# Summing over d on TensorE for the first piece of tiles 0, 1 and 14, and a new order of relus, copies and selects

## The diff under test

Tiles 0, 1 and 14 write the products of their first piece with d outermost, and PE sums them over d into the place of the transposed sums. DVE reduces only their second piece, and does not overwrite the products until PE has read them. `select(tile + 1)` stands behind the multiplies of every tile, where it stood ahead of them from tile 1 on. ACT spreads the last tile behind the layers of half 6. In the last tile PE runs the first layer of tile 14 ahead of the sum of the first quarter, ACT copies that sum after tile 14's layers, DVE makes half of the last relus, and the last second layer goes by input chunk.

```diff
+PE_TILES = (0, 1, 14)
...
-                if 0 < t < LAST_TILE:
+                if 0 < t < LAST_TILE - 1:
                     spread(t + 1)
                 if t == LAST_TILE:
-                    copy_end_sums(0)
                     for m in range(K2):
                         first_relu(t // 2, m)
...
                     if t == LAST_TILE - 1:
                         layers_end(t // 2 - 1)
+
+                        spread(LAST_TILE)
...
             turn = len(TURNS) - 1
-            for q in range(1, QUARTERS):
+            for q in range(QUARTERS):
                 copy_end_sums(q)
-            for m in range(K2):
+            for m in range(0, K2, 2):
                 first_relu(turn, m)
-            layers_end(turn)
+            second_relu(turn, 0)
+            copy_y(turn)
...
+            def multiply_by_d(tile, distances, quarter, signal=True):
+
+                s, count = tile % SLOTS, len(distances)
+                shape = [P, count, F, D]
+                last = nc.vector.tensor_tensor(
+                    prod[:, quarter, :].rearrange("p (d r f) -> p r f d", r=count, f=F),
+                    emb_ps[:, tile % 2, :].rearrange("p (f d) -> p f d", d=D).unsqueeze(1).to_broadcast(shape),
+                    bass.AP(emb, s * RING * D + distances[0] * D, [[SLOTS * RING * D, P], [D, count], [D, F], [1, D]]),
+                    ALU.mult)
+                if signal:
+                    last.then_inc(multiplied, 1)
...
             def pairs(tile):
                 dve.wait_ge(emb_ready, 2 * (tile + 1))
                 if tile:
 
                     dve.wait_ge(reduced, PIECES * tile)
-                for piece in range(PIECES):
-                    multiply(tile, PIECE[piece], 2 * piece)
-                if tile == 0:
-                    select(1)
+                if tile - 1 in PE_TILES:
+                    dve.wait_ge(d_summed, PE_TILES.index(tile - 1) + 1)
+                if tile in PE_TILES:
+                    multiply_by_d(tile, QUARTER[0], 0, signal=False)
+                    multiply_by_d(tile, QUARTER[1], 1)
+                else:
+                    multiply(tile, PIECE[0], 0)
+                multiply(tile, PIECE[1], 2)
+                if tile < LAST_TILE:
+                    select(tile + 1)
...
                 for piece in range(PIECES):
-                    dve.wait_ge(multiplied, PIECES * tile + piece + 1)
-                    reduce(tile, 2 * piece, 2)
+                    if piece or tile not in PE_TILES:
+                        dve.wait_ge(multiplied, PIECES * tile + piece + 1)
+                        reduce(tile, 2 * piece, 2, PIECES if tile in PE_TILES else 1)
+
+            def last_relus():
+                turn, cols = len(TURNS) - 1, TURNS[-1][2]
...
+                    nc.vector.tensor_scalar(h1[:, m, cols], end_h1_ps[m], b1_sb[:, m:m + 1], 0.0,
+                                            ALU.add, ALU.max).then_inc(end_relu, 1)
...
             def last_pairs():
...
-                multiply(tile, QUARTER[0], 0)
+                if tile - 1 in PE_TILES:
+                    dve.wait_ge(d_summed, PE_TILES.index(tile - 1) + 1)
+                multiply_by_d(tile, QUARTER[0], 0)
...
             for tile in range(LAST_TILE):
-                if tile:
-                    select(tile + 1)
                 pairs(tile)
             last_pairs()
+            last_relus()
...
-                planes = prod[:, q, :].rearrange("p (q d) -> p d q", d=D)
+                planes = prod[:, q, :].rearrange("p (d q) -> p d q", d=D)
...
-                for c in range(K1):
+                for c in range(2 if tile in PE_TILES else 0, K1):
                     last = turned(zT_ps[:, c, :], tile, c)
                 last.then_inc(transposed, 1)
+
+            def sum_first_piece(tile):
+                pe.wait_ge(multiplied, PIECES * tile + 1)
+                pe.wait_ge(zT_copied, tile)
+                for q in range(2):
+                    last = summed(zT_ps[:, q, :], q)
+                last.then_inc(d_summed, 1)
...
             for t in range(LAST_TILE + 1):
                 if t:
                     transpose(t - 1)
+                if t == 0 and t in PE_TILES:
+                    sum_first_piece(t)
                 if t + 2 <= LAST_TILE:
                     look_up(t + 2)
+                if t == 1 and t in PE_TILES:
+                    sum_first_piece(t)
                 if t >= 2 and t % 2 == 0:
                     first_layer(t // 2 - 1)
                     if t == LAST_TILE - 1:
                         second_layer(t // 2 - 1, t)
                         output(t // 2 - 1)
+                        if t in PE_TILES:
+                            sum_first_piece(t)
...
+            first_layer(len(TURNS) - 2)
             end_transpose(0)
-            first_layer(len(TURNS) - 2)
             second_layer(len(TURNS) - 2, LAST_TILE)
             output(len(TURNS) - 2)
...
-            second_layer(len(TURNS) - 1, LAST_TILE)
-            output(len(TURNS) - 1)
+            last_second_layer()
+            last_output()
```

More of the change, by code:

```diff
@@ L50, in dlrm_tower @@
     IOTA = consts.shape[1] - max(k.inner for k in kinds)
+    WEIGHTS = 6
     assert K1 == QUARTERS and K2 == 4 and K3 == 2 and PAIRS + ND == K1 * P and F * QUARTERS == P
@@ L174, in dlrm_tower @@
         reduced = sem("reduced")
+        d_summed = sem("d_summed")
         transposed = sem("transposed")
@@ L185, in dlrm_tower @@
         y_stored = sem("y_stored")
+        end_relu = sem("end_relu")
         block = ctx.enter_context(nc.Block())
@@ L383, in _ @@
             spread(1)
-            act.wait_ge(weights_loaded, 16 * 6)
+            act.wait_ge(weights_loaded, 16 * WEIGHTS)
             MID = len(STEPS) // 2
@@ L534, in multiply, with reduce @@
                 last.then_inc(multiplied, 1)
-            def reduce(tile, first_quarter, quarters):
+            def multiply_by_d(tile, distances, quarter, signal=True):
[8 more added lines that the diff above has]
+                    last.then_inc(multiplied, 1)
+            def reduce(tile, first_quarter, quarters, count=1):
                 s, first = tile % SUM_SLOTS, first_quarter * P
@@ L540, in reduce @@
                     z[:, s, first:end], prod_flat[:, first * D:end * D].rearrange("p (q d) -> p q d", d=D),
-                    AX_X).then_inc(reduced, 1)
+                    AX_X).then_inc(reduced, count)
             def pairs(tile):
@@ L555, in pairs @@
                 for piece in range(PIECES):
-                    dve.wait_ge(multiplied, PIECES * tile + piece + 1)
-                    reduce(tile, 2 * piece, 2)
+                    if piece or tile not in PE_TILES:
[3 more added lines that the diff above has]
+                turn, cols = len(TURNS) - 1, TURNS[-1][2]
+                dve.wait_ge(weights_loaded, 16 * WEIGHTS)
+                for m in range(1, K2, 2):
+                    dve.wait_ge(h1_made, K2 * turn + m + 1)
+                    if m == 1:
+                        dve.wait_ge(h2_made, K3 * turn)
+                    nc.vector.tensor_scalar(h1[:, m, cols], end_h1_ps[m], b1_sb[:, m:m + 1], 0.0,
+                                            ALU.add, ALU.max).then_inc(end_relu, 1)
+                dve.wait_ge(h2_made, K3 * (turn + 1))
+                dve.wait_ge(y_made, turn)
+                nc.vector.tensor_scalar(h2[:, 1, cols], mlp_ps[:, 1, cols], b2_sb[:, 1:2], 0.0,
+                                        ALU.add, ALU.max).then_inc(end_relu, 1)
             def last_pairs():
@@ L689, in second_layer, with last_second_layer, last_output @@
                     last.then_inc(h2_made, 1)
+            def last_second_layer():
+                turn, cols = len(TURNS) - 1, TURNS[-1][2]
+                for c in range(K2):
+                    if c % 2:
+                        pe.wait_ge(end_relu, (c + 1) // 2)
+                    else:
+                        pe.wait_ge(h1_relu, K2 * turn + c // 2 + 1)
+                    for m in range(K3):
+                        last = nc.tensor.matmul(mlp_ps[:, m, cols], w2_sb[:, c, m * P:(m + 1) * P],
+                                                h1[:, c, cols], start=(c == 0), stop=(c == K2 - 1))
+                        if c == K2 - 1:
+                            last.then_inc(h2_made, 1)
+            def last_output():
+                turn, cols = len(TURNS) - 1, TURNS[-1][2]
+                pe.wait_ge(y_copied, turn)
+                pe.wait_ge(h2_relu, K3 * turn + 1)
+                pe.wait_ge(end_relu, K2 // 2 + 1)
+                for c in range(K3):
+                    last = nc.tensor.matmul(y_ps[:, 0:1], h2[:, c, cols], w3_sb[:, c:c + 1],
+                                            start=(c == 0), stop=(c == K3 - 1))
+                last.then_inc(y_made, 1)
             def output(turn):
@@ L703, in _ @@
             look_up(1)
-            pe.wait_ge(weights_loaded, 16 * 6)
+            pe.wait_ge(weights_loaded, 16 * WEIGHTS)
             for t in range(LAST_TILE + 1):
```

## What the kernel has to compute

```python
e = jnp.stack([tbl_0[ids[:, 0]], ..., tbl_31[ids[:, 31]]], axis=1)        # (2048, 32, 16)
z = jnp.sum(e[:, row, :] * e[:, col, :], axis=2)                          # 496 pairs, row < col
h = jnp.concatenate([z, dense_ctx], axis=1)                               # (2048, 512)
h = jnp.maximum(h @ W_top1 + b_top1, 0.0)                                 # 512 -> 512
h = jnp.maximum(h @ W_top2 + b_top2, 0.0)                                 # 512 -> 256
y = h @ W_top3                                                            # 256 -> 1
```

## The kernel as it stood

| what | value |
|---|---|
| median of the runs | 389.47 us |
| profiled execution: its time, its span | 388.25 us, 386.4 us |
| DVE busy | 356.4 us (92%) |
| PE busy | 303.0 us (78%) |
| ACT busy | 255.1 us (66%) |
| POOL busy | 260.0 us (67%) |
| reductions over d on DVE (L539) | 33, 133.3 us in all |
| multiplies into prod on DVE (L526) | 34, 131.4 us in all |

### Profiler output for the unedited kernel

One profiled execution on the slowest core, in us unless ns is written; L12 is line 12 of the kernel. 1 busy time (PEld: TensorE's weight loads), 2 busy tenths in 40 slices (PEclk: granted clock), 3 DMA queues, 4 the chain that ended last, 5 costly groups with the idle time before them and its releaser, 6 DMA issues.

```text
span 386.4 us, 8377 instructions
## 1 busy us (share of the span) xinstructions
PE 303.0 (78%) x3567; PEld 284.8 (74%) x3567; DVE 356.4 (92%) x245; ACT 255.1 (66%) x279; POOL 260.0 (67%) x276
## 2 busy tenths in 40 slices
PE   0156689935999799969994979689994999808985
PEld 0155589935999699969894969689984999607874
DVE  4789999999999999999999999999999999999900
ACT  2456166999989798988977698979977120102122
POOL 5778777777777777777777777777777777750000
PEclk9999899995899799989997899969996999868899
DMA  7977330102200030013000300000100000010000
GB/s 183 259 158 261 110 110 9 9 9 57 61 9 9 8 112 7 9 10 109 9 9 8 110 9 9 8 9 9 9 8 7 9 9 9 9 6 0 0 2 1
DMA packets 17518, 16.88 MB, mean 44 GB/s; under 512 B 9964, under 2 KB 15196, under 8 KB 17482
## 3 DMA queue, kind: packets, MB, share of 16 engines
q1 hardware_dynamic: 8499, 14.04, 11.9%
q0 software_dynamic: 8704, 2.25, 6.7%
q10 hardware_dynamic: 279, 0.07, 0.1%
HBM read 16.27 MB, written 0.07 MB: 42 GB/s over the span
## 4 chain that ended last, share of the span: by engine, by line
POOL 67%; issue 22%; PE 8%; ACT 1%; DMA 1%; POOLq 0%
POOL emb L274 67%; PE mlp_ps L676 2%; PE mlp_ps L687 2%; PE emb_ps L620 2%; DMA emb<-table,ids_all 1%; PE rows_ps L658 1%; ACT h L333 1%; PE mlp_ps L698 1%; DMA ids_first<-ids 0%; PE late_ps L658 0%; ACT h L341 0%; POOLq L75 0%; ACT zT L325 0%; PE mlp_ps L624 0%; ACT emb L313 0%
## 5 line engine op out<-in xcount | busy, mean ns | idle before, releaser
L274 POOL DMA_INDIRECT emb<-table,ids_all x255 | 243.0, 953 | 77.7 <-issue 77.7
L609 PE MATMUL late_ps<-parts,hot 125*128 125x160 bf16 x1920 | 139.5, 236 | 7.9 <-DVE hot L484 4.5
L609 PEld LDWEIGHTS late_ps<-parts,hot 125*128 125x128 bf16 x1920 | 136.2, 99 | 8.8 <-DVE hot L484 4.7
L539 DVE TENSOR_REDUCE z<-prod 128x256 f32<-128x4096 f32 (+3 forms) x33 | 133.3, 4075 | 0.0
L526 DVE TENSOR_TENSOR prod<-emb_ps,emb 128x4096 f32<-128x4096 f32 (+3 forms) x34 | 131.4, 3902 | 0.1
L285 ACT ACTIVATE hot<-wide,const 125x1024 bf16<-125x1024 f16 (+2 forms) x88 | 104.9, 1228 | 0.0
L294 ACT ACTIVATE hot<-hot,const 125x2048 bf16<-125x2048 bf16 (+2 forms) x56 | 97.7, 1766 | 0.1
L609 PE MATMUL rows_ps<-parts,hot 125*128 125x64 bf16 (+1 forms) x1056 | 49.6, 221 | 24.7 <-DVE hot L492 17.8
L609 PEld LDWEIGHTS rows_ps<-parts,hot 125*128 125x128 bf16 x1056 | 48.4, 115 | 26.1 <-DVE hot L492 17.8
L676 PE MATMUL mlp_ps<-zT,w_sb 128*128 128x256 f32 (+1 forms) x256 | 57.3, 383 | 12.2 <-ACT h L333 11.5
L676 PEld LDWEIGHTS mlp_ps<-zT,w_sb 128*128 128x128 f32 x256 | 47.8, 199 | 19.4 <-ACT h L333 12.3
(11 more groups left out here) (42 smaller groups left out, 124.3 us busy)
## 6 DMA issues: line engine op xcount, KB each, us to landing
wide<-numbers_dram SPq DMA_DIRECT2D x8, 960.0 KB, 5.9
emb<-table,ids_all POOLq DMA_INDIRECT x255, 2.4
prod<-tables SPq DMA_DIRECT2D x4, 700.0 KB
w_sb<-w SPq DMA_DIRECT2D x1, 1024.0 KB
w_sb<-w SPq DMA_DIRECT2D x1, 512.0 KB
w_sb<-tables SPq DMA_DIRECT2D x1, 350.0 KB
h<-tables SPq DMA_DIRECT2D x1, 336.0 KB
prod<-tables SPq DMA_DIRECT2D x4, 81.2 KB
```

The source lines that it names most:

```text
L274: nc.gpsimd.indirect_dma_start(emb[:, s, f * D:(f + 1) * D], None, gathered_tables[f - LOOKED], bass.IndirectOffsetOnAxis(ap=at, axis=0)). ...
L539: nc.vector.reduce_sum(z[:, s, first:end], prod_flat[:, first * D:end * D].rearrange("p (q d) -> p q d", d=D), AX_X).then_inc(reduced, 1)
L609: last = nc.tensor.matmul(rows_of(n, f), hot[n][0:k.rows, half % 2, a, f * HALF + i * P:f * HALF + (i + 1) * P], parts[n][0:k.rows, part, ...
```

## A guess before measuring

DVE was taken to set the pace at 20.2 us a tile; early savings vanish in its wait for PE, old slack absorbs the later delay, and the end adds about 3 us: 392.5 us, range 386.5 to 398.

## Measured

The edit cost 1.9% of the run time.

Against the kernel before in the same measurement (390.03 us), the changed kernel takes 397.21 us (396.36 to 398.07, four runs): ratio 1.0186, 95% interval 1.0152 to 1.022. It is slower by 7.2 us. The profiled execution took 397.06 us with a span of 395.3 us, 8.9 us over the span before.

What follows compares the result with a forecast made beforehand.

Steps and rivals of the forecast that it cites:

- Both early savings: Tiles 0 and 1: reduction time saved on DVE is lost waiting for PE; tile 2 multiplies at 94.4 us, 1.5 us late.
- look-up 3, behind the transposes, at 87: PE's queue early on: this look-up ends at 87 us, then the sum of tile 1 ends at 94.4.
- The rhythm stays 20.2 us: DVE from tile 2 on: each tile still takes 20.2 us, running 1.5 us late.
- Look-up 15 is late: Near the end: it finishes near 338 us, half 6's layers at about 358, tile 14's sum holds DVE until about 366.
- The old end had slack behind DVE: Last tile: some 11 us of slack absorbs DVE's 14 us delay, so tile 14's first layer starts near 367 us.
- The new end adds 3 us: After tile 14's first layer: the first quarter's sum follows, 3.74 us less about 1 and 0.5; its copy waits 0.5.
- Contiguous planes: Sums on PE: a quarter costs 3.74 us like the first layer's 32 instructions, not the strided 7.12; 7.5 us per tile.
- The way to the other side: PE clears its queue sooner, last multiply starts at 348.2 us, kernel about 384; faster by over 0.5% had chance 0.22.

## Looking back

### Why the prediction was right on the direction and short on the size

The forecast was 392.5 us, 3 us more than before, in a range of 386.5 to 398. The kernel took 397.21 us, 7.2 us more than before, near the upper end of that range.

The main cause of the slowdown is that PE makes the sums of tiles 0 and 1 in a queue that it works through in order, between look-ups of some 11 us, and the sum of tile 1 stands behind look-up 3. DVE may not overwrite the products until PE has read them, and stood still for 12.7 us. With tile 1's sum alone moved ahead of that look-up, the wait was 1.7 us, and the ratio to the kernel before went from 1.0186 to 0.9972 (some 8 us; the profiled spans, 395.3 and 382.8 us, show more, since the second is of that kernel's fastest execution). With no early sums at all (the sum of tile 14 kept) the ratio was 0.9942 and the span 383.3.

The changed kernel built up part by part, each row from a run with one part more:

| kernel | span, us | step, us | ratio to before | step by the ratio |
|---|---|---|---|---|
| before | 386.4 | | 1 | |
| only the new order of the end | 378.0 | -8.4 | 0.9783 | -2.2%, -8.4 us |
| and select behind the multiplies | 379.0 | +1.0 | 0.9831 | +0.5%, +1.9 us |
| and the sum of tile 14 on PE | 383.3 | +4.3 | 0.9942 | +1.1%, +4.3 us |
| and the sums of tiles 0 and 1 on PE: the change | 395.3 | +12.0 | 1.0186 | +2.4%, +9.5 us |

A span is of one execution; by the ratios, which rest on several executions each, the last step is about 9.5 us (2.4% of 389) rather than 12.

The steps depend on their order: with select ahead of the multiplies all three sums cost 4.1 us of span together, with select behind them 16.3 (3.1 and 13.8 by the ratios). Select behind the multiplies makes look-up 3 start at 79.95 us, so late that PE stood idle for 4.8 us before it, and everything behind it in the queue is late with it. With select ahead it started at 75.04, and the sum behind it ended at 92.8, just before DVE was through with tile 1 at 93.1. DVE's wait then stood ahead of select 2, for a look-up behind the sum of tile 0, and was 6.6 us.

Point by point:

- *Both early savings are lost in DVE's wait for sum 1.* Right, and shown. The size was wrong: forecast was a multiply of tile 2 at 94.4 us, 1.5 us late; it came at 99.42, 6.6 us late. The wait itself was forecast well, from 82 to 94.4 us, 12.4 us; it was 12.7. Both of its ends came 5 us late, and the failed step is the one before it, "look-up 3, behind the transposes, at 87". It left out what else that look-up waits for. The forecast had DVE through with tile 1 at 82 us, which leaves the products with d outermost no price above plain ones; it was 86.7. The 4,096 of a first piece take 7.40 us, while a plain multiply of 4,096 takes 4.10 (8.20 for two), 3.3 us more in each of tiles 0 and 1. So the multiplies of tile 1 ran to 79.3 us, the select followed them, and the look-up could start only at 79.95. PE had idled for 4.8 us; the granted clock was 0.54 of full speed in the next stretch, near the lower level of 1.2 GHz, and the first 66 matmuls took 3.85 us instead of 2.29. The look-up ended at 92.1 instead of 87. No run had the early sums at the price of plain products, so this share of the 5 us is read from the rows.
- *The rhythm stays 20.2 us.* Nearly: from tile 2 to tile 14 it was 20.38 us a tile against 20.18, which is 2.4 us over twelve tiles. The multiply now comes right behind the reductions whose products it overwrites and starts 0.11 us after they end; with a select between, select and multiply each started 0.07 to 0.08 us before the recorded end of the one ahead. That fits the 0.2 us. With nothing of tiles 0, 1 and 14 summed on PE, it was 20.18 us a tile with select ahead of the multiplies and 20.38 with select behind them, so the place of the select makes the difference; that it is this wait, no run showed by itself.
- *Look-up 15 is late, half 6's layers end about where they did, and sum 14 holds DVE until about 366 us.* Right in kind: 371.8 us, the 7.4 us sum behind an output that ended at 364.5. The error is what the early tiles handed on. With the sum of tile 14 alone, it held DVE for 7.6 us and cost 4.3 us of span.
- *The old end had slack behind DVE, and tile 14's first layer starts near 367 as before.* The slack was there: DVE's last reduction ended 19.4 us ahead of the end of the span before and 7.0 us ahead after, 12.4 us less, where some 11 had been forecast. But the first layer started at 372.70 against 367.01, and these 5.7 us are nearly the whole miss: the span was 395.3 us where 3 us over the old one, 389.4, had been forecast.
- *The new end adds 3 us.* Right: from the start of tile 14's first layer to the end of the span it was 22.6 us, against 19.4 before. But the forecast never gave a price to the new end alone; with none of the sums of tiles 0, 1 and 14 on PE it makes the span 8.4 us shorter. Half 6's layers then end at 349.5 us instead of 359.7, since their relus no longer wait behind the last gather, and tile 14's first layer starts at 353.6 instead of 367.0; the parts of the new end were not timed apart. The late select and the sums spent all of that and more.
- *Contiguous planes cost PE 3.74 us a quarter, 7.5 us a tile.* Right: 7.35 and 7.39 us.
- *The way to the other side, about 384 us: the sum of tile 1 hides behind DVE's work.* It did not, it ended 12.6 us after DVE was through with tile 1. Moved ahead of the look-up, where it all but hides, the kernel took 387.65 us.

By the Trainium skill, page "SBUF — State Buffer", section "SBUF: two separate sides", SBUF has lines of 16 bytes and each access that crosses into a new line pays. The rows of this case agree with it on both sides of the layout. With neighbours 64 bytes apart PE's sum of a quarter took 7.12 us, with neighbours side by side 3.74. The clock is not the reason: within the 7.12 us the granted clock fell from full speed to 0.50 and came back, and PE did 6 to 7 matmuls a microsecond at either level, each with a weight load of 293 to 313 ns, where it is 190 to 192 ns with neighbours side by side. DVE, which now writes the products 512 bytes apart, went from 2.23 to 3.74 us for 2,048 products. The layout moved the price from PE to DVE, and of the 4.2 us of reduction saved on a tile, 3.3 were paid back in its multiplies. That the stride of the output is the cause, and not the extra dimension of the access, was not tried apart.

### What to carry to other kernels

When work moves from a busy engine to one with idle time, ask where in the other engine's queue it stands and what waits ahead of it there: 7.4 us of sum made the other engine wait 12.7 us behind an 11 us look-up and 1.7 us ahead of it. Two reorderings that each cost little (1 us for the select, 4.1 us for the sums) can cost 17.3 us together (by the ratios 1.9, 3.1 and 15.7) when one delays what the other stands behind. And a new layout has a price on the engine that writes it, to be set against what it saves there: here 3.3 of 4.2 us. Last, a change of several parts should be timed part by part: here one part alone was worth 2.2%, and was hidden under the rest.

### What was not expected of the hardware

A multiply of 2,048 f32 products cost DVE 3.74 us when each was written 512 bytes from the last, and 2.23 us when they were written side by side; both inputs were read in order in either case. That is 1.8 against 1.1 ns an element. The extra 1.5 us is more than two thirds of what leaving out the reduction of the same products saves (2.1 us, half of the 4.2 us for 4,096).

TensorE's clock shows what an idle stretch costs. The windows of the kernel after, around look-up 3 and its idle time (busy time and count by engine, then PEclk, the granted clock as a share of full speed):

```profile
75.10:79.90 4.80, 0.04 (x1) 0.00 (x0) 4.80 (x5) 4.80 (x5) 3.58 (x5) 1.00 0.08 9
79.90:83.60 3.70, 3.65 (x66) 3.68 (x67) 3.70 (x6) 3.70 (x4) 2.79 (x4) 0.54 0.09 7
83.60:92.00 8.40, 8.40 (x125) 8.40 (x124) 3.14 (x1) 8.40 (x8) 6.30 (x7) 1.00 0.09 9
```

PE did nothing for 4.8 us, and the stretch behind that ran near 1.2 GHz before it was back at 2.4. The 1.6 us that it lost went straight into DVE's wait, because the look-up was on the path then. At the end of the kernel, with none of these sums on PE and select ahead, the 32 matmuls of tile 14's first layer took 6.43 us at a granted clock of 0.57; with select behind they took 3.84, at full speed.

The two kernels with only the late sum, or with the sum of tile 1 ahead of its look-up, spread wider (384.7 to 391.1 us) than the kernel before beside them (388.2 to 390.3). Part of it lies outside the span: in three of their executions the time was 3.0 to 3.5 us over the span, where it is at most 1.9 us over it in the kernel before. Where the spread comes from is open; the profiled executions are from its fast side.
